# Two pairs of windows stacked in 128 rows per transpose, weights stored twice

## The diff under test

The biases of queries, keys, values, projection and first layer are no longer carried by a row of ones. Each transpose takes two pairs, so its output fills 128 rows: even pairs in rows 0 to 63 (side 0), odd pairs in rows 64 to 127 (side 1). The weights are stored in both halves of the rows, and each product reads one half of the rows. Bias is added by ScalarE (queries, first layer), GpSimd (keys, and the projection's in the copy of the residual), or folded ahead into the projection's bias (values).

```diff
-        xt = sb("xt", [P, 512])
+        xt = sb("xt", [P, 2 * P])
-        hid = sb("hid", [P, 2, 512])
+        hid = sb("hid", [P, 2, 2, 2 * P])
+def side_rows(side):
+    return slice(side * C, side * C + C)
...
         def pe_transpose(pe, out, x):
             settle(pe)
-            for p in range(PAIRS):
-                i = nc.tensor.transpose(out[0:C, p * P:(p + 1) * P], x[:, p, :], ident[:, :])
+            for a in range(2):
+                i = nc.tensor.transpose(out[:, a * P:(a + 1) * P], x[:, 2 * a:2 * a + 2, :].rearrange("p a c -> p (a c)"), ident[:, :])
             return i
...
-        def pe_qk(pe, group):
-            pe.wait_ge(xt_ready, group.g + 1)
-            nc.tensor.matmul(ps_a[:, :], w_qkv[:, 0:2 * C], xt[:, :], start=True, stop=True).then_inc(qk_psum, 1)
+        def pe_qk(pe, group, side):
+            g, rows = group.g, side_rows(side)
+            if side == 1:
+                pe.wait_ge(xt_ready, g + 1)
+            else:
+                pe.wait_ge(qk_low, g + 1)
+            by_side = ps_a[:, :].rearrange("m (a e x) -> m a e x", e=2, x=P)
+            i = nc.tensor.matmul(by_side[:, :, side, :], w_qkv[rows, 0:2 * C], xt[rows, :].rearrange("c (a x) -> c a x", x=P),
+                                 start=True, stop=True)
+            i.then_inc((qk_psum, qk_low)[side], 1)
...
-        def pe_v(pe, group):
-            pe.wait_ge(qk_ready, group.g * 2 + 2)
-            for p in range(PAIRS):
-                i = nc.tensor.matmul(ps_a[:, p * C:(p + 1) * C], xt[:, p * P:(p + 1) * P], w_qkv[:, 2 * C:3 * C],
+        def pe_v(pe, group, side):
+            g, rows = group.g, side_rows(side)
+            if side == 0:
+                pe.wait_ge(qk_ready, g * 2 + 2)
+            else:
+                pe.wait_ge(v_up, g + 1)
+            for a in range(2):
+                p = 2 * a + side
+                i = nc.tensor.matmul(ps_a[:, p * C:(p + 1) * C], xt[rows, a * P:(a + 1) * P], w_qkv[rows, 2 * C:3 * C],
                                      start=True, stop=True)
-            i.then_inc(v_psum, 1)
+            i.then_inc((v_up, v_psum)[side], 1)
...
         def pe_up(pe, group):
             pe.wait_ge(xt2_ready, group.g + 1)
             after(pe, out_ready, group.g)
-            for f, bank in enumerate((ps_c, ps_d)):
-                nc.tensor.matmul(bank[:, :], w_up[:, f * P:(f + 1) * P], xt2[:, :], start=True, stop=True).then_inc(h_psum, 1)
+            for f in range(2):
+                for side, bank in enumerate((ps_c, ps_d)):
+                    rows = side_rows(side)
+                    i = nc.tensor.matmul(bank[:, f * 2 * P:(f + 1) * 2 * P], w_up[rows, f * P:(f + 1) * P], xt2[rows, :],
+                                         start=True, stop=True)
+                    if f == 1:
+                        i.then_inc(h_psum, 1)
...
-            nc.scalar.copy(xt[0:C, :], ps_a[0:C, :]).then_inc(xt_ready, 1)
+            nc.scalar.copy(xt[:, :], ps_a[:, 0:2 * P]).then_inc(xt_ready, 1)
...
-            for f, bank in enumerate((ps_c, ps_d)):
-                act.wait_ge(h_psum, g * 2 + (f + 1))
-                nc.scalar.activation(hid[:, f, :], bank[:, :], ACT.Gelu).then_inc(h_ready, 1)
+            for side, bank in enumerate((ps_c, ps_d)):
+                act.wait_ge(h_psum, g * 2 + (side + 1))
+                for f in range(2):
+                    i = nc.scalar.activation(hid[:, f, side, :], bank[:, f * 2 * P:(f + 1) * 2 * P], ACT.Gelu, bias=b_up[:, f:f + 1])
+                i.then_inc(h_ready, 1)
...
-            nc.gpsimd.tensor_copy(xr[:, group.odd, :, :], xa[:, group.odd, :, :]).then_inc(xr_ready, 1)
+            nc.gpsimd.tensor_tensor(xr[:, group.odd, :, :], xa[:, group.odd, :, :],
+                                    b_proj[:, :].unsqueeze(1).broadcast_to([P, PAIRS, C]), ALU.add).then_inc(xr_ready, 1)
...
                     do(pe_scores, 0, 2)
+                    do(pe_qk, 1, 1)
                     do(pe_up, -2)
-                    do(pe_qk, 1)
+                    do(pe_qk, 1, 0)
                     do(pe_probs_t, 0, 1)
                     do(pe_pv, 0, 0)
 
                     do(pe_scores, 0, 3)
-                    do(pe_v, 1)
+                    do(pe_v, 1, 0)
                     do(pe_probs_t, 0, 2)
+                    do(pe_v, 1, 1)
                     do(pe_ot, -1)
                     do(pe_pv, 0, 1)
 
                     do(pe_scores, 1, 0)
-                    do(pe_proj, -1)
+                    do(pe_proj, -1, 0)
                     do(pe_probs_t, 0, 3)
+                    do(pe_proj, -1, 1)
```

More of the change, by code:

```diff
@@ L109, in settle @@
     engine.nop(nofuse=True)
-def ones_row(ap):
-    return ap[C:C + 1]
+def side_rows(side):
+    return slice(side * C, side * C + C)
 def tokens(ap, half):
@@ L143, in swin_block @@
         b_down = sb("b_down", [P, C])
[L144 to L147, removed]
+        norm_g = sb("norm_g", [P, 2])
+        norm_b = sb("norm_b", [P, 2])
+        b_qkv = sb("b_qkv", [C, 3])
+        b_up = sb("b_up", [P, 2])
+        b_proj = sb("b_proj", [P, C])
+        v_wide = sb("v_wide", [C, P])
         ident = sb("ident", [P, P])
@@ L169, in swin_block @@
         oa = sb("oa", [P, PAIRS, C])
-        ot = sb("ot", [P, 512])
+        ot = sb("ot", [P, 2 * P])
         x1 = sb("x1", [P, 2, PAIRS, C])
         x1b = sb("x1b", [P, 2, PAIRS, C])
-        xt2 = sb("xt2", [P, 512])
-        hid = sb("hid", [P, 2, 512])
+        xt2 = sb("xt2", [P, 2 * P])
+        hid = sb("hid", [P, 2, 2, 2 * P])
         xo = sb("xo", [P, 2, PAIRS, C])
@@ L188, in swin_block @@
         prep_act = sem("prep_act")
-        row_moved = sem("row_moved")
         x_in = [sem("x_in0"), sem("x_in1")]
@@ L202, in swin_block @@
         bias_set = sem("bias_set")
-        pe_fold = sem("pe_fold")
+        pe_fold, wide_ready = sem("pe_fold"), sem("wide_ready")
+        qk_low, v_up, proj_up = sem("qk_low"), sem("v_up"), sem("proj_up")
         def fill_bias():
@@ L221, in swin_block @@
         with nc.Block() as block:
-            n_loads = 12 if k else 15
+            n_loads = 19 if k else 23
             @block.sync
@@ L228, in _ @@
                 sp.wait_ge(zeroed, 3)
[L229 to L232, removed]
+                for side in range(2):
+                    rows = side_rows(side)
+                    load(w_qkv[rows, :], V["qkv_t"][k])
+                    load(w_proj[rows, :], V["proj_t"][k])
+                    load(w_up[rows, :], V["w1_t"][k])
+                load(b_proj[:, :], V["proj_b"][k:k + 1, :].broadcast_to([P, C]))
                 load(w_down[:, :, :], V["w2_t"][k].rearrange("(f p) c -> p f c", p=P))
                 load(b_down[:, :], V["b2"][k:k + 1, :].broadcast_to([P, C]))
[L235 to L241, removed]
+                with nc.allow_non_contiguous_dma(reason="columns of 64"):
+                    load(b_qkv[:, :], V["qkv_b"][k:k + 1, :].rearrange("a (j c) -> c (a j)", c=C))
+                    load(b_up[:, :], V["b1"][k:k + 1, :].rearrange("a (f p) -> p (a f)", p=P))
+                    for side in range(2):
+                        rows = side_rows(side)
+                        for t, names in ((norm_g, ("n1g", "n2g")), (norm_b, ("n1b", "n2b"))):
+                            for j, name in enumerate(names):
+                                load(t[rows, j:j + 1], V[name][k:k + 1, :].rearrange("a c -> c a"))
                 if k == 0:
@@ L259, in _ @@
                     sp.dma_start(masks[HALF:HALF + N, :, :], V["masks"].rearrange("m q k -> q m k")).then_inc(bias_set, 16)
-                sp.wait_ge(prep, 8)
-                sp.dma_start(ones_row(w_qkv), folded[:, 0:3 * C]).then_inc(row_moved, 16)
-                sp.dma_start(ones_row(w_up), folded[:, 3 * C:]).then_inc(row_moved, 16)
             @block.gpsimd
@@ L295, in _ @@
                 nc.vector.memset(xa[:, :, :, :], 0.0)
-                for t in (xt, ot, xt2):
-                    nc.vector.memset(t[C:P, :], 1.0)
                 if k == 0:
@@ L310, in _ @@
                 nc.vector.memset(v_blk[HALF:P, :, :, :, HV + HD:HV + HD + 1], 1.0)
-                dve.wait_ge(loaded, 16 * (16 if k == 0 else 12))
+                dve.wait_ge(loaded, 16 * n_loads)
                 dve.wait_ge(pe_fold, 1)
[L314 to L317, removed]
+                nc.vector.tensor_tensor(b_qkv[:, :], ps_a[0:C, 0:3], b_qkv[:, :], ALU.add).then_inc(prep, 1)
+                nc.vector.tensor_tensor(b_up[:, :], ps_c[:, 0:2], b_up[:, :], ALU.add).then_inc(prep, 1)
+                nc.vector.tensor_scalar(w_qkv[:, :], w_qkv[:, :], norm_g[:, 0:1], None, ALU.mult).then_inc(prep, 1)
+                nc.vector.tensor_scalar(w_up[:, :], w_up[:, :], norm_g[:, 1:2], None, ALU.mult).then_inc(prep, 1)
                 dve.wait_ge(prep, 8)
-                dve.wait_ge(row_moved, 32)
+                nc.vector.tensor_copy(v_wide[:, :], b_qkv[:, 2:3].broadcast_to([C, P])).then_inc(wide_ready, 1)
```

(35 more changed lines are left out.)

## The program it belongs to

```python
def _swin_block(x, p, shift, rpi, amask):
    h = _layernorm(x, p['n1g'], p['n1b']).reshape(B, H, W, C)
    xw = _window_partition(jnp.roll(h, ...) if shift > 0 else h)
    qkv = (xw @ p['qkv_w'].T + p['qkv_b']).reshape(B_, N, 3, NH, HD).transpose(2, 0, 3, 1, 4)
    attn = jnp.einsum('bhnd,bhmd->bhnm', q * SCALE, k) + p['rpb'][rpi].transpose(2, 0, 1)[None]   # + amask
    attn = jax.nn.softmax(attn, axis=-1)
    o = jnp.einsum('bhnm,bhmd->bhnd', attn, v).transpose(0, 2, 1, 3).reshape(B_, N, C)
    o = o @ p['proj_w'].T + p['proj_b']
    x = shortcut + _window_reverse(o, B)          # rolled back if shift > 0
    y = _layernorm(x, p['n2g'], p['n2b'])
    y = jax.nn.gelu(y @ p['w1'].T + p['b1'], approximate=False)
    return x + y @ p['w2'].T + p['b2']
```

## Baseline

| | before |
|---|---|
| median time | 10258.31 us (10256.11 to 10258.72, 3 runs) |
| profiled execution: time, span | 10251.14 us, 10249.4 us |
| TensorE (PE) busy over the span | 8511.0 us (83%) |
| VectorE (DVE) busy | 5785.9 us (56%) |
| ScalarE (ACT) busy | 3560.9 us (35%) |
| GpSimd (POOL) busy | 4074.8 us (40%) |
| transposes of 64 channels (L420), normalized x | x2048, 318.7 us busy |
| first layer (L502) | x1024, 586.8 us busy |
| copies out of the transposes, 64x512 (L541, L547), one | 578 and 579 ns |
| Gelu over 128x512 (L554), one | 597 ns |
| Gelu's and Exp's table loads, one of each per group | 1283 ns |

### Its profile

One profiled execution on the slowest core, in us unless ns is written; L12 is line 12 of the kernel. 1 busy time (PEld: TensorE's weight loads), 2 busy tenths in 40 slices (PEclk: granted clock), 3 DMA queues, 4 the chain that ended last, 5 costly groups with the idle time before them and its releaser, 6 DMA issues. The chain is left out here.

```text
span 10249.4 us, 237126 instructions
## 1 busy us (share of the span) xinstructions
PE 8511.0 (83%) x80590; PEld 5737.5 (56%) x80590; DVE 5785.9 (56%) x16784; ACT 3560.9 (35%) x6946; POOL 4074.8 (40%) x6724
## 2 busy tenths in 40 slices
PE   7999999996889888888739978997997999365774
PEld 5666666664555555555526655665665666244442
DVE  7888888885666666666533333333333333355554
ACT  4555555553555555555401111111111111111332
POOL 4665556653555555555400101001001001377675
PEclk9999999997999999999869999998998999555886
DMA  0000000000000000000030000000000000111213
GB/s 7 13 12 11 13 13 11 11 13 14 12 14 15 15 16 16 16 15 17 11 124 2 2 3 2 2 2 3 2 2 3 2 2 2 30 42 37 101 52 132
DMA packets 335996, 207.76 MB, mean 20 GB/s; under 512 B 269670, under 2 KB 309802, under 8 KB 335530
## 3 DMA queue, kind: packets, MB, share of 16 engines
q1 hardware_dynamic: 295274, 114.14, 4.5%
q10 hardware_dynamic: 11328, 56.64, 1.4%
q0 software_dynamic: 28928, 30.08, 0.9%
HBM read 101.12 MB, written 125.31 MB: 22 GB/s over the span
## 5 line engine op out<-in xcount | busy, mean ns | idle before, releaser
L647 POOL TENSOR_SCALAR k_rows<-kt,head_mask 64x196 f32<-64x196 f32 x3840 | 1691.6, 458 | 1288.4 <-ACT kt L525 1234.6
L572 DVE TENSOR_REDUCE row_max<-bank 128x8 f32<-128x392 f32 x1024 | 576.0, 563 | 972.5 <-PE bank L451 960.8
L535 ACT COPY probs_t<-bank 128x512 f32<-128x512 f32 x1024 | 599.8, 586 | 1406.0 <-PE bank L462 1381.8
L451 PE MATMUL bank<-k_rows,q_rows 128*64 128x392 f32 x3840 | 1004.2, 547 | 4.9 <-POOL k_rows L647 4.5
L475 PE MATMUL bank<-v_blk,probs_t 128*64 128x18 f32 x16384 | 923.7, 214 | 1.7 <-DVE oa L598 1.7
L475 PEld LDWEIGHTS bank<-v_blk,probs_t 128*64 128x64 f32 x16384 | 821.6, 137 | 168.8 <-issue 160.2
L1521 POOL TENSOR_SCALAR f_d_ends<-f_dps,f_cnow 128x64 f32<-128x64 f32 x56 | 23.9, 442 | 1952.8 <-DVE f_dps L1435 1952.8
L371 POOL TENSOR_TENSOR ln_rstd<-ln_var,neghalf 128x4 f32<-128x4 f32 x512 | 519.3, 1014 | 574.8 <-DVE ln_var L348 574.8
L462 PE MATMUL bank<-ident,probs 128*128 128x128 f32 x4096 | 635.5, 278 | 63.2 <-ACT probs L529 62.8
L575 DVE TENSOR_TENSOR probs<-bank,row_max 128x392 f32<-128x392 f32 x1024 | 581.9, 568 | 106.5 <-DVE row_max L572 0.5
L420 PE MATMUL bank<-ident,ln_xn 128*64 128x128 f32 x2048 | 318.7, 293 | 361.3 <-DVE ln_xn L357 302.6
(11 more groups left out here) (377 smaller groups left out, 16958.7 us busy)
## 6 DMA issues: line engine op xcount, KB each, us to landing
seats<-zero ACTq DMA_DIRECT2D x32, 528.0 KB, 5.5
e_rows<-seats SPq DMA_DIRECT2D x128, 132.0 KB
first<-xo SPq DMA_DIRECT2D x256, 49.0 KB
xa<-shifted_in SPq DMA_DIRECT2D x256, 49.0 KB
second<-xo SPq DMA_DIRECT2D x256, 49.0 KB
answers<-zero ACTq DMA_DIRECT2D x14, 896.0 KB, 12.3
r_xg<-x_tokens SPq DMA_DIRECT2D x49, 256.0 KB
x_all<-x_tokens ACTq DMA_DIRECT2D x14, 896.0 KB
```

What stands on the lines that cost most here:

```text
L451: i = nc.tensor.matmul(ps_s[p % 2][HALF * half:HALF * half + HALF, 0:KEYS], q_rows[:, u, w, :], rows_of(group)[:, u, w, :, :].rearrange("p ...
L535: nc.scalar.copy(probs_t[:, p % 2, :, :].rearrange("p a b -> p (a b)"), ps_pt[p % 2][:, :]).then_inc(pt_ready, 1)
L572: nc.vector.tensor_reduce(row_max[:, p % 2, :], s, AX.X, ALU.max).then_inc(max_ready, 1)
L647: i = nc.gpsimd.tensor_scalar(rows_of(group)[0:C, u, windows, h, :], src_k, head_mask[:, h:h + 1], 1.0, ALU.mult, ALU.mult)
```

## A guess before measuring

A cycle with VectorE was taken to set the period: each of 256 groups longer by 1.1 us with overlap, 1.8 without, 280 to 460 us in all, plus a few for setup; 10610 us, 8 in 10 between 10430 and 10840.

## Measured

Slower: a run takes 13.7% more time than it did.

| | before | after |
|---|---|---|
| median time, 4 runs each | 10257.21 us | 11660.38 us (11631.45 to 11674.74) |
| ratio | | 1.1365, 95% interval 1.1341 to 1.139 |
| profiled execution: span | 10249.4 us | 11669.8 us |
| granted clock of TensorE over the span | 0.912 | 0.768 |
| TensorE busy | 8511.0 us | 9835.3 us |

The account below looks back on a forecast made before the run.

Parts of the forecast that it names:

- the price of the clock: Attention blocks: TensorE gaps of one to three microseconds threaten the first block's full clock; no time was added for it.
- The order step: Values' second half behind the transposes of probabilities: VectorE idles until it ends, about 1.1 us more in each group.
- The exponential came no earlier: Per group: queries' half and Gelus eat what transposes and overlap save; without overlap the exponential comes 0.7 us later.
- the residual and the Gelus: Added work: two more Gelu instructions, some 0.35 us together, and a wider residual on GpSimd, off the path.
- The overlap of the two sides: First layer (1.96 us): four products whose halves use different rows and banks; if they overlap, 0.9 us goes.
- The halved transposes: Half of twelve transposes per group removed, at about 0.15 us each, saving 0.9 us.

## Review

### Why the prediction had the direction and missed the size

The main cause: TensorE runs at half clock for 68% of the first block and 58% of the second, where it was 2% and 14%, because the change makes its work thinner: products over 64 rows instead of 128, half of the transposes of 64 channels gone, longer waits. The granted clock of the blocks fell from 0.99 and 0.93 to 0.66 and 0.71, and they take 1383 of the 1420 us by which the profiled execution grew. Of these 1288 us are busy time of TensorE and 95 us idle time; 16 products of the second layer that took 2.00 us at full clock took 3.68 us at half. That the clock carries a large part is shown by adding useless products to TensorE in one of its waits: the clock rose to 0.78 and 0.87, and the blocks became 579 us shorter, with 620 us less of busy time. Which part of the change costs how much clock is shown only in pieces, below.

The prediction said 10610 us, 10430 to 10840; measured were 11660.38 us, a loss of 1403 us against a forecast of some 350. "Slower" came true, but for the most part through a cost that the sum did not hold.

- **The step that failed is the price of the clock, put at nothing.** The prediction said that gaps of one to three microseconds "threaten the full clock of the first block", and put nothing for it into the sum: all terms were taken from rows at full clock. The first block had been at 1.00 in the stretch that was read, with TensorE busy for 573 of 600 us; that it could fall there without longer waits was not seen. What the runs showed in place of this step is half clock for 68% and 58% of the blocks. With values, projection, queries, keys and first layer reading 64 rows (their biases left out), and nothing else changed in the kernel before, the first block's clock fell to 0.73 and the block took 662 us more, with 32 us of idle time in all; in the fall that was read, TensorE had been busy all of the 6 us ahead. So gaps were only one of the ways; fewer rows is another.
- **The order step held as a mechanism.** Predicted was that the second half of the values, placed behind the transposes of the probabilities, makes VectorE idle for 1.1 us per group. With this order alone put into the kernel before, VectorE waited 1.19 us per group there. Its price was under-sized: the blocks took 488 us more and not 280, 308 us of them idle time of TensorE, whose waits for the exponential grew as well (63 to 174 us), and 180 us busy time at a clock of 0.94 and 0.89. In the changed kernel it matters less: with the old order put back there, 198 us came back, 193 us of them in the second block. A likely reason, not tested apart, is that in the first block TensorE, at half clock, sets the pace, and VectorE waits for it elsewhere too (4.40 us for scores in the group read).
- **The exponential came no earlier, as predicted, but later.** TensorE's products wait 288 us for it in all, 63 before. With queries, keys and Gelu done as before and their biases left out, the waits were 211 us and the blocks 436 us shorter, so only a part of the longer wait comes from that work. The prediction had the residual and the Gelus, and missed the keys, which GpSimd spreads in 524 ns each instead of 457, with a second column to read; that they are in the path is not shown, as TensorE waits for them for 6.4 us in all.
- **The overlap of the two sides is there.** Queries, keys and first layer together take 2.57 us in the changed kernel (1415.24 to 1417.81), mostly at half clock; the same columns over rows 0 to 63 alone, at half clock, took 5.48 us from first to last (3.78 and 1.91 us, when only the products' rows were cut to 64 in the kernel before). The Trainium skill, "TensorE: Matmul & The Clock Gate", section "Part 3: Packing small matmuls — row/col tiling", says that products in different row groups run at once; this trace agrees, with a factor near two, of which the clock's rise near the end of the 2.57 us gives a little. So the saving was there, and was lost to the clock.
- **The halved transposes came** (L427: 2 instructions per tile instead of 4), and they too take work from TensorE that might have kept its clock up. That part was not run alone.

The Trainium skill, "TensorE: Matmul & The Clock Gate", section "What's actually happening", says that "the default state is throttled, and activity releases the throttle". The traces agree only in part: in the changed kernel the clock rises while TensorE is busy, during the first layer's products (0.84 in the microsecond from 1417, 1.00 after it), but before that it stays at half for some 20 us at a time with TensorE busy throughout. The Trainium skill, "TensorE: Matmul & The Clock Gate", section "Why this matters for your kernels", names idle gaps between bursts as what brings the half clock back. Here it also came back without any gap, in the kernel before with its products cut to 64 rows; the measurement decides.

What stays open: how the loss divides. The old order gave back 198 us in all; in the blocks alone, old order and full rows together gave back 183 us, the old work of ScalarE and GpSimd 436 us, and none of them brought the clock back to 0.99 and 0.93. The parts don't add up, as each changes the clock under which the others run. Fewer transposes, the cut of queries, keys and first layer in two, and 64 rows together with the new order in the kernel before, were not tested by themselves.

### What to carry to other kernels

Before pricing a change that takes work off TensorE in a stretch where TensorE is the limit, look at the granted clock there and at what holds it up: here the same instructions at half clock cost far more than the overlap saved. Packing that reads fewer rows or leaves more waits is to be tried together with a look at the clock: here some 0.9 us of transposes (six of 0.156 us) and an overlap were saved, and each group still became 5.4 us longer (1383 us over 256 groups). And when a product is cut in halves, look at who waits for the last half: a half that stands behind another engine's result delays all that follows it in order.

### What the runs showed of the hardware that was not expected

- In the kernel before with its products cut to 64 rows, the clock fell from 1.00 to 0.50 with TensorE busy for all of the 6 us ahead, when products over 64 and 17 rows and of 18 columns came one behind the other, and the first block stood at 0.73; with 128 rows it stayed at 0.99.
- In the changed kernel with all 128 rows read and the old order, rows filled with zero weights and rows filled with real ones gave the same clock (0.78 and 0.73 in both) and the same blocks (6043 and 6037 us).
- About a thousand useless products' instructions more in each block made the changed kernel 567 us faster (11092.95 against 11660.38 us).
- A low clock once reached lasted: some 20 us in the first block of the changed kernel, with TensorE busy for every one of them, against some 3 us per group in the second block before. There the clock fell about 1 us after a wait of 1.89 us for the normalized values (from 1.00 to 0.50 in the microsecond from 3413), and rose again in the first layer's products.
